# Second attention of a hybrid layer: scores made twice, values of four heads as weights

### What is the reference?

```python
def attn_b(x, Wq, Wk, Wv, Wo):          # x: (2, 512, 256), already normed
    q, k, v = [(x @ W.T).reshape(B, T, 16, 16).transpose(0, 2, 1, 3) for W in (Wq, Wk, Wv)]
    att = einsum('bhtd,bhsd->bhts', q, k) / sqrt(16) + triu(neg, k=1)
    z = einsum('bhts,bhsd->bhtd', softmax(att), v)
    return z.transpose(0, 2, 1, 3).reshape(B, T, 256) @ Wo.T
```

### What was edited?

The norm is part of the attention's block, batch by batch. The weights of q, k and v are loaded during the experts of the first layer, and GpSimd splits them at the end of that phase. For each head a stack of 128 rows is made for q and one for k: three blocks of 16 rows with the halves (lo, hi, hi for one and hi, hi, lo in the other order), two rows for the shift (zeros, later minus the row maximum, in q's stack; ones in k's), and zeros below, which GpSimd writes during the experts. The blocks go from SBUF to DRAM and are fetched as stacks. The scores are then one product per tile. They are made a first time, three heads ahead, for the maximum alone; the maxima are split by GpSimd, turned by TensorE, copied by ScalarE and put into the two rows of q's stack by DMA. The second time the product is made the other way round, keys by queries, with the maximum in it, and ScalarE exponentiates it straight into the layout that the values need. The values are multiplied as f32 in one product each: the weights are the values of four heads, 32 columns per head, of which sixteen are ones and give the row sum. The 32 rows of the head are copied out, turned four heads at a time, and divided by the sum. Projections of the second batch and the output projections are spread between the heads. The heads are unrolled where there had been a loop over the two batches.

```diff
                     load(sp, e, e)
+                if mha is not None:
+                    mha.load(sp)
...
-                with pool.Fori(0, PAIRS) as i:
-                    for s in range(2):
+                if mha is not None:
+                    for e in range(EXPERTS):
                         for half in range(2):
-                            weigh(pool, i * 2 + s, half, s, i)
+                            weigh(pool, e, half, e % 2, e // 2)
+                        if e % 2 == 1:
+                            mha.clear(pool, e // 2)
+                else:
+                    with pool.Fori(0, PAIRS) as i:
+                        for s in range(2):
+                            for half in range(2):
+                                weigh(pool, i * 2 + s, half, s, i)
                 for half in range(2):
                     weigh(pool, EXPERTS, half, 0, PAIRS)
+                if mha is not None:
+                    mha.split(pool)
...
+    def load(self, sp):
+        for n, w in enumerate(("mha_wq", "mha_wk", "mha_wv")):
+            sp.dma_start(self.w_raw[n][:, :, :], self.c.dram[w].rearrange("(k p) m -> p k m", p=P)
+                         ).then_inc(self.w_in.sem, 16)
+    def clear(self, pool, h):
+        for x in (self.qs, self.ks):
+            pool.memset(x[:, h, :].bitcast(F32), 0.0)
+    def split(self, pool):
+        pool.wait_ge(self.w_in.sem, self.w_in.at(48))
+        for n in range(3):
+            pool.tensor_copy(self.w_hi[n][:, :, :], self.w_raw[n][:, :, :]).then_inc(self.w_hi_done.sem, 1)
+        for n in range(3):
+            pool.wait_ge(self.w_hi_done.sem, self.w_hi_done.at(n + 1))
+            pool.tensor_tensor(self.w_lo[n][:, :, :], self.w_raw[n][:, :, :], self.w_hi[n][:, :, :].bitcast(F32),
+                               ALU.subtract)
...
-        def values(pe, b, h, kts):
-            j = h % MHA_HALF
-            col = h // MHA_HALF * HALF_COLS + j * P
-            pe.wait_ge(v_lo_done.sem, v_lo_done.at(b + 1))
-            if j == 0 and kts[0] == 0:
-                pe.wait_ge(a.o_lo_done.sem, a.o_lo_done.at(2 * b + h // MHA_HALF))
-            a.values(pe, MHA_HEADS * b + h, h % 2, kts, lambda kt: (v_hi[:, kt, col:col + P], v_lo[:, kt, col:col + P]),
-                     start=j == 0, stop=j == MHA_HALF - 1)
...
+        def store_rows(sp, b, half, which):
+            n = 2 * half + which
+            for i, src in sorted(enumerate(ROWS_OF[which]), key=lambda block: block[1] is d_lo):
+                done = lo_done if src is d_lo else hi_done
+                sp.wait_ge(done.sem, done.at(4 * b + n + 1))
+                sp.dma_start(scratch[b, half, which, :, i * MHA_D:(i + 1) * MHA_D, :],
+                             src[:, n, b * SEQ:(b + 1) * SEQ].bitcast(F32)).then_inc(stored[2 * b + half].sem, 16)
+        def fetch_stack(sp, b, half, heads, which, into):
+            sp.wait_ge(below_stored.sem, below_stored.at(128))
+            sp.wait_ge(stored[2 * b + half].sem, stored[2 * b + half].at(96))
+            if b == 1:
+                sp.wait_ge(rescored.sem, rescored.at(QT * MHA_HALF * (half + 1)))
+            sp.dma_start((qs, ks)[which][0:MHA_SHIFTED, MHA_HALF * half + heads.start:MHA_HALF * half + heads.stop, :
+                                         ].bitcast(F32),
+                         scratch[b, half, which, heads, :, :].rearrange("h r s -> r h s")).then_inc(into.sem, 16)
...
+        def scores(pe, u, i):
+            h, t, e = u % MHA_HEADS, i, QT * u + i
+            if i == 0:
+                pe.wait_ge(stack_of(u).sem, stack_of(u).at(32))
+            pe.wait_ge(maxed.sem, maxed.at(e - 1))
+            w = max(256, P * (t + 1))
+            pe.matmul(S[e % 2][:, 0:w], qs[:, h, t * P:(t + 1) * P], ks[:, h, 0:w], start=True, stop=False,
+                      skip_group_check=True)
+            pe.matmul(S[e % 2][:, t * P:(t + 1) * P], eye16[:, :], mask16[:, :], start=False, stop=True,
+                      skip_group_check=True).then_inc(scored.sem, 1)
...
+        def maximum(dve, u, i):
+            t, e = i, QT * u + i
+            dve.wait_ge(scored.sem, scored.at(e + 1))
+            dve.tensor_reduce(negmax[:, u, t:t + 1], S[e % 2][:, 0:P * (t + 1)], AX_X, ALU.max, negate=True
+                              ).then_inc(maxed.sem, 1)
...
+        def split_shift(pool, u):
+            pool.wait_ge(maxed.sem, maxed.at(QT * (u + 1)))
+            pool.tensor_copy(shift[:, u, 0:QT], negmax[:, u, :]).then_inc(shift_hi.sem, 1)
+            pool.wait_ge(shift_hi.sem, shift_hi.at(u + 1))
+            pool.tensor_tensor(shift[:, u, QT:2 * QT], negmax[:, u, :], shift[:, u, 0:QT].bitcast(F32), ALU.subtract
+                               ).then_inc(shift_lo.sem, 1)
+        turned_rows = R[0:2 * QT, 0:P]
...
+        def turn_shift(pe, u):
+            pe.wait_ge(shift_lo.sem, shift_lo.at(u + 1))
+            pe.wait_ge(rows_done.sem, rows_done.at(u))
+            pe.transpose(turned_rows, shift[:, u, :].bitcast(F32), c.ident[:, :]).then_inc(shift_turned.sem, 1)
+        def take_rows(act, u):
+            act.wait_ge(shift_turned.sem, shift_turned.at(u + 1))
+            act.copy(rows[:, u % 4, :], turned_rows).then_inc(rows_done.sem, 1)
+        def place_rows(sp, u):
+            h = u % MHA_HEADS
+            sp.wait_ge(rows_done.sem, rows_done.at(u + 1))
+            for n in range(2):
+                row = qs[MHA_ROWS + n:MHA_ROWS + n + 1, h, :].bitcast(F32)
+                sp.dma_start(bass.AP(tensor=row.tensor, offset=row.offset, ap=[list(row.ap[0]), [P, QT], [1, P]]),
+                             rows[n * QT:(n + 1) * QT, u % 4, :]).then_inc(rows_in[u % 4].sem, 16)
...
+        def rescore(pe, u, kt):
+            h = u % MHA_HEADS
+            if kt == 0:
+                pe.wait_ge(rows_in[u % 4].sem, rows_in[u % 4].at(32 * (u // 4 + 1)))
+            pe.wait_ge(exped.sem, exped.at(QT * u + kt - 1))
+            q0 = min(kt * P, SEQ - 256)
+            pe.matmul(T[kt % 2][:, 0:SEQ - q0], ks[:, h, kt * P:(kt + 1) * P], qs[:, h, q0:SEQ], start=True, stop=False,
+                      skip_group_check=True)
+            pe.matmul(T[kt % 2][:, kt * P - q0:(kt + 1) * P - q0], mask16[:, :], eye16[:, :], start=False, stop=True,
+                      skip_group_check=True).then_inc(rescored.sem, 1)
...
+        def exp(act, u, kt):
+            act.wait_ge(rescored.sem, rescored.at(QT * u + kt + 1))
+            act.wait_ge(pv_done.sem, pv_done.at(u - 1))
+            q0 = min(kt * P, SEQ - 256)
+            act.activation(prob_part(u, kt, kt, QT), T[kt % 2][:, kt * P - q0:SEQ - q0], ACT.Exp
+                           ).then_inc(exped.sem, 1)
+        def values(pe, u, kt):
+            b, h = divmod(u, MHA_HEADS)
+            if kt == 0:
+                pe.wait_ge(exped.sem, exped.at(QT * (u + 1)))
+                pe.wait_ge(v_done.sem, v_done.at(2 * (b + 1)))
+                pe.wait_ge(o_taken.sem, o_taken.at(u - 1))
+            g = h // MHA_GROUP * MHA_GROUP
+            ins = pe.matmul(O[u % 2][:, kt * P:SEQ], v[:, QT * b + kt, g:g + MHA_GROUP, :].rearrange("p h d -> p (h d)"),
+                            prob_part(u, kt, kt, QT), start=kt == 0, stop=kt == QT - 1, skip_group_check=True)
+            if kt == QT - 1:
+                ins.then_inc(pv_done.sem, 1)
+        def take_outputs(act, u):
+            j = u % MHA_GROUP
+            act.wait_ge(pv_done.sem, pv_done.at(u + 1))
+            act.wait_ge(o_turned.sem, o_turned.at(u // MHA_GROUP))
+            act.copy(oT[j * V_COLS:(j + 1) * V_COLS, :], O[u % 2][j * V_COLS:(j + 1) * V_COLS, :]
+                     ).then_inc(o_taken.sem, 1)
...
+                for u in range(MHA_UNITS):
+                    place_rows(sp, u)
+                    if u in (1, 2):
+                        fetch_stack(sp, 0, 1, slice(0, MHA_HALF), u - 1, stack_in[2])
+                    if u in (4, 5, 6, 7):
+                        store_rows(sp, 1, (u - 4) // 2, u % 2)
+                    if u in (9, 10):
+                        fetch_stack(sp, 1, 0, slice(0, MHA_HALF), u - 9, stack_in[3])
+                    if u in (17, 18):
+                        fetch_stack(sp, 1, 1, slice(0, MHA_HALF), u - 17, stack_in[4])
...
+                pe.wait_ge(lo_done.sem, lo_done.at(4))
+                pe.wait_ge(v_done.sem, v_done.at(2))
+                for u in range(MHA_LEAD - 1):
+                    turn_shift(pe, u)
+                for u in range(MHA_UNITS):
                     for t in range(QT):
-                        scores(pe, b, 0, t)
-                    for h in range(MHA_HEADS):
-                        for t in range(QT):
-                            if h + 1 < MHA_HEADS:
-                                scores(pe, b, h + 1, t)
-                            a.turn(pe, MHA_HEADS * b + h, h % 2, t)
-                            if h > 0 and t in (1, 3):
-                                values(pe, b, h - 1, [0] if t == 1 else [1, 2, 3])
-                        if h == MHA_HALF + 1:
```

(216 more changed lines are left out.)

232 lines of the change are left out of this document (111 added, 121 removed).

### What did one profiled run look like?

The page is one execution under the profiler, slowest core; times in us unless marked ns, Lnnn a source line. Parts: engine busy times, 40 slices in busy tenths (PEclk is TensorE's granted clock), DMA queues, the critical chain, the costliest instruction groups (busy, mean ns, idle before and its releaser), DMA issues. The chain is left out here.

```text
span 2634.6 us, 48739 instructions
## 1 busy us (share of the span) xinstructions
PE 2442.0 (93%) x14504; PEld 2055.1 (78%) x14504; DVE 1856.9 (70%) x3953; ACT 1529.2 (58%) x3729; POOL 1345.9 (51%) x1362
## 2 busy tenths in 40 slices
PE   5899999779999999789996999978999999969998
PEld 2788888668888888678885676757888888858887
DVE  5788888778888888645555465677888888755555
ACT  2566666467877787433332454557878777623333
POOL 1566666367767676223333333448767676413232
PEclk8899999889999999889998798989999999979999
DMA  1000000100101000033331000010000000023332
GB/s 35 12 11 10 13 9 10 40 13 21 33 1 33 1 24 1 14 102 104 111 107 51 1 1 1 0 42 19 25 17 19 16 21 3 1 67 110 109 108 86
DMA packets 100587, 92.46 MB, mean 35 GB/s; under 512 B 12050, under 2 KB 90178, under 8 KB 100420
## 3 DMA queue, kind: packets, MB, share of 16 engines
q1 hardware_dynamic: 100420, 90.45, 11.1%
HBM read 89.09 MB, written 1.32 MB: 34 GB/s over the span
## 5 line engine op out<-in xcount | busy, mean ns | idle before, releaser
L286 POOL TENSOR_TENSOR f0g_prob<-f0g_prob,f0g_rinv 128x128 f32<-128x128 f32 (+3 forms) x256 | 230.5, 901 | 134.6 <-DVE f0g_rinv L279 128.8
L286 POOL TENSOR_TENSOR f1g_prob<-f1g_prob,f1g_rinv 128x128 f32<-128x128 f32 (+3 forms) x256 | 230.7, 901 | 134.2 <-DVE f1g_rinv L279 128.6
L1737 POOL TENSOR_TENSOR f1e_scaled<-f1e_gate,f1e_weight 128x512 f32<-128x512 f32 x66 | 85.4, 1294 | 239.8 <-ACT f1e_gate L1724 236.8
L1737 POOL TENSOR_TENSOR f0e_scaled<-f0e_gate,f0e_weight 128x512 f32<-128x512 f32 x66 | 85.4, 1294 | 239.7 <-ACT f0e_gate L1724 236.7
L286 POOL TENSOR_TENSOR a_prob<-a_prob,a_rinv 128x512 f32<-128x512 f32 x128 | 133.3, 1041 | 132.8 <-DVE a_rinv L279 129.9
L307 ACT CAST f0g_pt_hi<-f0g_T 128x128 fp32r<-128x128 f32 (+3 forms) x256 | 109.4, 428 | 90.1 <-PE f0g_T L293 89.8
L286 POOL TENSOR_TENSOR b_prob<-b_prob,b_rinv 128x128 f32<-128x128 f32 (+3 forms) x128 | 91.9, 721 | 135.9 <-DVE b_rinv L279 135.8
L307 ACT CAST f1g_pt_hi<-f1g_T 128x128 fp32r<-128x128 f32 (+3 forms) x256 | 109.4, 428 | 89.3 <-PE f1g_T L293 88.9
L263 DVE TENSOR_REDUCE f0g_negmax<-f0g_S 128x1 f32<-128x128 f32 (+3 forms) x256 | 124.0, 484 | 44.9 <-PE f0g_S L258 44.7
L263 DVE TENSOR_REDUCE f1g_negmax<-f1g_S 128x1 f32<-128x128 f32 (+3 forms) x256 | 124.0, 484 | 44.7 <-PE f1g_S L258 44.6
L273 ACT ACTIVATE f1g_prob<-f1g_S,f1g_negmax 128x128 f32<-128x128 f32 (+3 forms) x256 | 136.1, 532 | 25.6 <-DVE f1g_negmax L263 22.4
(11 more groups left out here) (522 smaller groups left out, 9709.4 us busy)
## 6 DMA issues: line engine op xcount, KB each, us to landing
f0e_weight<-w_table SPq DMA_DIRECT2D x33, 512.0 KB, 3.7
f1e_weight<-w_table SPq DMA_DIRECT2D x33, 512.0 KB, 3.6
hT<-in_L_ffn_Wo SPq DMA_DIRECT2D x64, 128.0 KB, 2.1
f0g_wq_raw<-in_L_ffn_Wq SPq DMA_DIRECT2D x32, 128.0 KB, 2.3
f0m_raw<-in_L_ffn_Wg SPq DMA_DIRECT2D x32, 128.0 KB, 2.1
f0m_raw<-in_L_ffn_Wu SPq DMA_DIRECT2D x32, 128.0 KB, 2.3
f0m_raw<-in_L_ffn_Wd SPq DMA_DIRECT2D x32, 128.0 KB, 2.2
f1g_wq_raw<-in_L_ffn_Wq SPq DMA_DIRECT2D x32, 128.0 KB, 2.3
```

The lines of the kernel that those rows point to most:

```text
L286: pool.tensor_tensor(part, part, self.rinv[:, n].broadcast_to([P, w]), ALU.mult).then_inc(self.normed.sem, 1)
L1737: pool.tensor_tensor(scaled[half][:, :], gate[half][:, :], weight[slot][:, half * 512:half * 512 + 512], ALU.mult).then_inc(weighed.sem, 1)
```

### What were the times without the change?

| what | value |
|---|---|
| time, median of 3 runs | 2630.64 us (2629.4 to 2632.21) |
| the profiled execution's own time | 2636.34 us |
| its span | 2634.6 us |
| TensorE busy | 2442.0 us, 93% of the span |
| VectorE busy | 1856.9 us, 70% |
| ScalarE busy | 1529.2 us, 58% |
| GpSimd busy | 1345.9 us, 51% |
| granted TensorE clock, mean | 0.949 |
| DMA | 92.46 MB, 35 GB/s mean |

### What was expected?

TensorE was taken to bound the heads. Start 30, 32 heads at 5.7 us (182), tail 9 and weight split 3 make 224 us, 82 less; with some more from a better clock, 2543 us, range 2508 to 2580.

### What happened to the run time?

Faster: a run takes 3.4% less time than it did.

The kernel after takes 2540.68 us (median of four runs, 2540.16 to 2543.06) beside 2631.43 us for the kernel before in the same set of runs. The ratio is 0.9655, with a 95% interval of 0.9638 to 0.9671: 91 us faster. The forecast was 2543 us, in a range of 2508 to 2580. A kernel can also run in a slower state in some executions; all ratios here compare the executions in the faster state alone.

What follows compares the result with a forecast made beforehand.

Steps and rivals of the forecast that it cites:

- a smaller number of products per head: Rewritten heads: ten transposes and two of every three score and value products go; a second set of single score products comes.
- the 124.02 of 128 us: First batch's sixteen heads, 1462 to 1590 us: TensorE busy that long, so taken to hold the stage, 8.0 us a head.
- The sum: Rewritten stage afterwards: start about 30 us, 32 heads at 5.7 (182), tail 9, weight split 3; 224 us, 82 less.
- A head with its share of projections and output work: Each of 32 heads after the change: 5.7 us at the stage's clock, 0.84, with turn of maxima and hidden work.
- the other work: Projections and output work hidden between the heads: about 25 us in all.
- the 0.1 us of a mask: Masks in each head: eight at an estimated 0.1 us each, adding 0.8 us.
- The start: Ahead of the heads: about 30 us instead of 44, a trip through DRAM replacing weight splits.
- The end: Tail after the last heads: 9 us, where about 5 was counted before.
- GpSimd's weight split: After the last expert, ahead of the rewritten stage: adds 3 us.
- ScalarE doesn't bind: In each head: ScalarE needs about 3 us, with 0.69 for its longest exponential and no sum reads.
- the round trip of the maxima: Each head's maximum, split, turn, copy and DMA into the stack, made with a lead of three heads.
- The forecast's way to a slower kernel: Round trip and 0.8 MB stack fetches in one queue not hidden: 10 us a head, about 2685 us; slower given 0.05.

### Why was the prediction right, and where it was not?

The forecast was 2543 us, by a smaller number of products per head; 2540.7 us were measured, 91 us faster than before. The total was right, and the main part of the reason was missing.

**The main cause.** The larger part of the gain comes from score products that span all 128 rows, as every other product of a head does, and not from their smaller number. With that alone done to the kernel before, with the same products and columns (it then adds up the scores of four heads, so only its time is of use), the time fell to 2578.7 us, a ratio of 0.9786. With that alone undone in the kernel after (scores over the 50 rows that hold data), it rose to 2607.9 us, a ratio of 0.9897. Ratios to the kernel before, with 95% intervals:

| | scores over part of the rows | scores over 128 rows |
|---|---|---|
| heads as before | 1 | 0.9786 (0.9768 to 0.9803) |
| heads as after | 0.9897 (0.9880 to 0.9915) | 0.9655 (0.9638 to 0.9671) |

Along the first row it is 56 us, along the second 64 us. The new order of work is worth 27 us with short products and 34 us with full ones.

**What the rows do.** When a product over 32 or 50 rows stands beside one over 128, the second starts later than it would behind one of its own row count. A head at full clock, without other work in it, took 6.39 us before and 5.32 us with its scores over 128 rows; in the new order it took 6.63 us with scores over 50 rows and 4.57 us over 128. A head of the old order changes 8 times between short and full products, one of the new order 16 times, since it makes the scores twice, each time with masks over 128 rows between them. So it is 1.07 us for 8 changes and 2.06 us for 16, 0.13 us a change, and multiplied by 32 heads 34 and 66 us. With scores and masks over 50 rows, which leaves 8 changes and doubles the short products, the head of the new order took 5.92 us: the changes cost the time, and not the short products. The Trainium skill, in "TensorEngine Tiling (Array Packing)", section Tiling Modes, Key Properties, says that changing the tiling mode, and not just the tile, drains TensorE. The timelines agree if products over 32 or 50 rows run in another mode than those over 128, which no run here shows by itself: from a 50-row mask to a 50-row score it is 0.04 us, as between 128 rows, and from a mask over 128 rows to a score over 50 it is 0.16 us.

**And the clock.** Over the heads the granted clock was 0.86 before, 0.98 with the scores over 128 rows, 0.99 in the kernel after. Of the 56 us that the full rows bring to the old heads, 34 are the changes; the rest, some 22 us, goes with the low stretches. Between 1476 and 1494 us the kernel before ran at 0.50, or 1.2 GHz, with TensorE busy for 18.00 of 18 us, and a head there took 11.22 us in place of 6.39. Compared head by head with the kernel with full rows, and without the changes, the old heads in the four low stretches are 10, 4, 4 and 4 us longer, and the others are not. Stretches of that kind came within the heads also with scores over 32 rows in the new order (1650 to 1690 us, in its one execution), and with scores and masks over 50 rows (1620 to 1680 us); in the two kernels with 128 rows throughout none in the heads lasts longer than 7 us. With scores alone over 50 rows the heads stood at 0.50 only until about 1480 us. Why the clock falls was not settled: no experiment separated it from the changes, and ten executions of the kernel with scores and masks over 50 rows had mean clocks from 0.925 to 0.955.

**The step that failed.** The forecast took the 124.02 of 128 us that TensorE counts as busy for time that its products need, and so let the gain follow from the products removed. The busy time of the kernel before held the waits at 8 changes of each head and the stretches at half clock. Taking two of three score products from the old heads, once they were over 128 rows, brought 7.5 us (2571.2, one run, beside 2578.7 us), where that reasoning asked for 42; the chain from maximum to exponential then held a head at 5.1 us. The sum has no term for rows, so it would have been the same for stacks of 50 rows, and these took 2607.9 us, outside the range. That the stacks were filled with zeros to 128 rows made the sum fit; in this the forecast was lucky.

**The terms of the sum.**
- A head with its share of projections and output work was put at 5.7 us, at the clock of 0.84; it took 4.94 us, at 0.99. That is 24 us less than forecast over 32 heads. The terms that were named, 1.3 us for the two sets of scores, 0.8 for the masks and at most 2.35 for the values, add up to 4.45 us, and a head without other work took 4.57. What was too much is the other work, put at 25 us where the heads that hold some are longer by about 16 us together, and the low clock. No row stood behind the 0.1 us of a mask; the product behind a mask starts 0.04 us later if it is a score and 0.07 us later if it is of the values, about 0.4 us for eight. A 512-column score in turn is followed by its mask after 0.32 us, not after the 0.24 us that the forecast had read between two products of the experts.
- The start was put at 30 us and took 45. TensorE waits 15.7 us there: 8.6 us for the first stacks out to DRAM and back, 2.7 us for the next, 4.4 us for the rows of maxima behind other transfers. Of the 44 us ahead of the heads in the kernel before, the forecast said that nothing was streamed in them; TensorE was busy for 26.71 of them, mostly with the projections, which stay.
- The end was put at 9 us beside 5 before; it takes 13.4 us, beside 11 before. So the stage before was 312 us long, not the 306 of the sum.
- GpSimd's weight split was put at 3 us on the path; the first instruction after the experts comes 0.7 us later than before.
- That ScalarE doesn't bind was right: it is busy for 83.73 of 158 us of the heads. That the round trip of the maxima is hidden between heads was right as well: TensorE waited for these rows once, for 4.4 us ahead of the first head. The forecast's way to a slower kernel, a round trip of the maxima that takes 10 us a head and 2685 us in all, did not come about.

The two large errors, 24 us too slow in the heads and 15 us too fast in the start, stood against each other; that too is luck, and it is why the total came out so close.

### What carries over to other kernels?

Look at the number of rows of each product before counting products: where products over 32 or 50 rows alternate with others over 128, each change costs about 0.13 us here, and rows of zeros that make them alike add no columns. Read a busy TensorE by the distances between the starts of its products and by the granted clock of the stretch, since neither shows in the busy share. And when a total agrees with the forecast, check its terms one by one, for errors of opposite sign agree too.

### What did the runs show that was not expected?

- A 512-column score over 50 rows and one over 128 rows take the same columns, and yet a head of the new order takes 6.63 us with the one and 4.57 us with the other, both at a granted clock of 1.00.
- TensorE's clock can stay at half for tens of microseconds while the engine counts as busy all the time: with scores and masks over 50 rows it was 0.50 for all of the 60 us from 1620 to 1680, busy for 60.00, after 140 us at 1.00 in the same work.
